# Placing the start of the TensorE block in a 256-slot instruction block from the first iteration, and moving one down projection

## What was changed

The alignment is made before `take_in(n)` of every step from n = 0, and its place is slot 104 of 256 where it was slot 42 of 128. In iteration 51 (STEPS + 3) `down(46)` is issued after `hidden(47, 0)`, where it stood ahead of `turn_normal(47)`. In iteration 52 `down(47)` follows `hidden(47, 2)` as before.

```diff
-BLOCK, SLOT = 128, 42
+BLOCK, SLOT = 256, 104
...
-            def align_block(n):
-
-                if live(n - DEEP):
-                    t.addr_align(BLOCK, offset=SLOT, max_nops=0)
+            def align_block():
+
+                t.addr_align(BLOCK, offset=SLOT, max_nops=0)
...
                 if live(n):
-                    align_block(n)
+                    align_block()
...
-                if live(n - 5):
+                if live(n - 5) and n < STEPS + 3:
                     freed((s_xl, n), (s_hm[2], n - 5))
                     down(n - 5)
...
                     hidden(n - 4, 0)
+                if live(n - 5) and n >= STEPS + 3:
+                    freed((s_xl, n), (s_hm[2], n - 5))
+                    down(n - 5)
```

## The computation

```python
def attn_layer(x, Wqkv, qs, ksc, Wo):
    q, k, v = jnp.split(x @ Wqkv, 3, -1)        # 16 heads of 64
    q = l2norm(q) * qs; k = l2norm(k) * ksc      # then rotary tables on q and k
    out = local_attention(q, k, v)               # windows of 32 that see themselves and the one before
    return out @ Wo
def ffn_layer(x, g, bln, W1, b1, W2, b2):
    hg = norm(x) * g + bln @ W1 + b1
    a, gate = jnp.split(hg, 2, -1)
    return a * gelu(gate) @ W2 + b2
for i in range(6):
    x = attn_layer(shift_tokens(x), ...) + x
    x = ffn_layer(shift_tokens(x), ...) + x
```

## The kernel as it stood

| what | value |
|---|---|
| time, median of 3 runs (lowest, highest) | 1537.56 us (1534.16, 1537.81) |
| the profiled execution: its own time, its span | 1533.61 us, 1531.8 us |
| TensorE, ScalarE, VectorE, GpSimd busy | 97%, 90%, 87%, 81% of the span |
| granted TensorE clock, whole span | 0.994 |
| instruction queue q8 | 217 packets, 3.56 MB |
| 60 to 90 us: TensorE, VectorE, GpSimd busy | 23.65, 28.04, 28.22 us |
| 90 to 120 us: TensorE, VectorE, GpSimd busy | 26.81, 25.51, 23.84 us |
| 1500 to 1532 us: TensorE busy, granted clock | 20.52 us, 0.78 |
| TensorE idle and put down to "issue", whole span | 5.5 us in 5 waits |

### Profiler output for the unedited kernel

How to read it: one execution, slowest core, us unless ns; L and a number is a source line. 1 busy time by engine, 2 the same in 40 slices (tenths; PEclk the granted TensorE clock), 3 DMA queues, 4 the chain that set the end, 5 groups by cost and what they waited for, 6 DMA issues and landing times.

```text
span 1531.8 us, 66396 instructions
## 1 busy us (share of the span) xinstructions
PE 1480.4 (97%) x26320; PEld 1278.3 (83%) x26320; DVE 1327.0 (87%) x2365; ACT 1381.5 (90%) x2647; POOL 1242.3 (81%) x1213
## 2 busy tenths in 40 slices
PE   6689999999999999999999999999999999999996
PEld 5568888888888888888888888888888888888885
DVE  6789998898989888988988898988889898889872
ACT  4578999999999999999999999999999999999996
POOL 5588888878888888888888888888888888887861
PEclk9999999999999999999999999999999999999998
DMA  6111221212121211222121213111121211111120
GB/s 181 36 44 44 54 54 51 53 35 57 48 61 52 67 39 42 61 58 62 45 59 34 54 48 80 51 49 49 35 53 42 63 35 48 37 47 44 40 53 19
DMA packets 96161, 79.89 MB, mean 52 GB/s; under 512 B 66282, under 2 KB 79598, under 8 KB 95854
## 3 DMA queue, kind: packets, MB, share of 16 engines
q1 hardware_dynamic: 94990, 75.34, 18.8%
q10 hardware_dynamic: 864, 0.26, 0.1%
HBM read 17.91 MB, written 1.05 MB: 12 GB/s over the span
## 4 chain that ended last, share of the span: by engine, by line
PE 91%; issue 4%; ACT 2%; DVE 2%; POOL 1%; DMA 0%; ACTq 0%; DVEq 0%; POOLq 0%
PE bank L1075 73%; PE bank L1190 11%; PE bank L1228 5%; PE bank L1160 1%; PE bank L1262 1%; DVE n L904 0%; DMA rot<-in_b_v 0%; ACT L611 0%; POOL rot L459 0%; ACT ot L691 0%; DVE es L935 0%; DVE parts L894 0%; DVE am L828 0%; ACTq L545 0%; POOL w_lo L446 0%
## 5 line engine op out<-in xcount | busy, mean ns | idle before, releaser
L459 POOL TENSOR_TENSOR rot<-parts 128x512 f32<-128x512 f32 x384 | 493.5, 1286 | 204.9 <-DVE parts L894 204.9
L894 DVE TENSOR_TENSOR parts<-bank,rtab 128x1024 f32<-128x1024 f32 x384 | 465.5, 1213 | 0.4 <-POOL rot L459 0.3
L470 POOL TENSOR_TENSOR rot<-rot,rnorm 128x512 f32<-128x512 f32 x384 | 391.0, 1046 | 0.4 <-DVE rnorm L920 0.4
L1075 PE MATMUL bank<-w_hi,x_hi 128*128 128x512 f32 x576 | 266.6, 463 | 7.4 <-DVE parts L894 4.9
L904 DVE TENSOR_REDUCE n<-sq 128x8 f32<-128x512 f32 x384 | 255.6, 667 | 18.6 <-ACT sq L622 18.6
L622 ACT ACTIVATE sq<-bank 128x512 f32<-128x512 f32 x384 | 231.3, 602 | 38.4 <-PE bank L1075 31.0
L684 ACT ACTIVATE pz<-bank 64x512 f32<-64x512 f32 x384 | 225.8, 588 | 3.8 <-PE bank L1228 0.4
L1075 PE MATMUL bank<-w_hi,x_lo 128*128 128x512 f32 x576 | 228.5, 397 | 0.0
L1075 PE MATMUL bank<-w_lo,x_hi 128*128 128x512 f32 x576 | 228.0, 396 | 0.0
L476 POOL TENSOR_TENSOR es<-es,r 128x512 f32<-128x512 f32 x192 | 200.5, 1045 | 28.3 <-DVE r L946 28.2
L1190 PE MATMUL bank<-ident,rot 128*128 128x128 f32 x1536 | 220.4, 276 | 2.3 <-POOL rot L470 1.8
(11 more groups left out here) (86 smaller groups left out, 2799.9 us busy)
## 6 DMA issues: line engine op xcount, KB each, us to landing
vb<-v SPq DMA_DIRECT2D x96, 384.0 KB, 4.0
w_new<-in_Wqkv SPq DMA_DIRECT2D x36, 256.0 KB, 4.0
vb<-v SPq DMA_DIRECT2D x48, 128.0 KB, 2.6
w_o<-in_Wo SPq DMA_DIRECT2D x12, 256.0 KB
xin<-x_tok SPq DMA_DIRECT2D x48, 64.0 KB, 2.1
xs<-x_tok SPq DMA_DIRECT2D x48, 64.0 KB, 2.0
xin<-x_tok SPq DMA_DIRECT2D x48, 56.0 KB, 3.0
xs<-x_tok SPq DMA_DIRECT2D x48, 56.0 KB, 3.1
```

The costliest lines, as they stand in the source:

```text
L459: g.tensor_tensor(rot[:, i * CH:(i + 1) * CH].rearrange(halves, z=2, c=HD), parts[:, b:b + CH].rearrange(halves, z=2, c=HD), parts[:, b + ...
L470: g.tensor_tensor(c, c, over(r, CHH, DH), ALU.mult).then_inc(s_sc[i], 1)
L894: d.tensor_tensor(parts[:, b:b + 2 * CH].rearrange("p (w h c) -> p w h c", w=2, c=DH), heads(bank[QK_BANK[i]][:, :]).unsqueeze(1).to_broad ...
L1075: return t.matmul(o, l, r, start=start, stop=stop, skip_group_check=True)
```

## On the chip

The edit hardly moved the run time (-0.29%).

| | before | after |
|---|---|---|
| median of 7 runs (lowest, highest) | 1537.81 us (1533.15, 1538.38) | 1531.31 us (1528.87, 1533.22) |
| ratio, 95% interval | | 0.9971 (0.996 to 0.9982) |
| the profiled execution: its own time, its span | 1533.61, 1531.8 us | 1530.7, 1528.9 us |
| instruction queue q8 | 217 packets | 242 packets |

The kernel became 0.29% faster, 4.5 us of 1537.8, with an interval of 2.8 to 6.2 us. That figure comes from the ratio in the table, which is not the quotient of the two medians: these lie 6.5 us apart. The profiled execution of before was one of its quick ones, so the two profiles differ by less, 2.9 us.

A forecast was written before the change was run, and what follows sets the result against it. The prediction took TensorE to bound the full pipeline, 29.84 of 30 us busy. Fill 3.5 us less, full pipeline 0 and drain 0 gave 1537.6 - 3.5 = 1534 us, range 1529 to 1541.

The forecast's parts named there:

- A block of instructions lay wholly inside the scores and was used up before the next arrived.: Fill, iterations 2 and 3: a 256-slot block inside the scores ran out early, giving stalls of 1.77, 1.61 and 1.44 us.
- The new place puts the boundary inside each scores stretch, with slower work in both blocks, and this takes away up to 4.8 us.: Fill: slot 104 of 256 from iteration 0 sets the boundary inside each scores stretch, removing up to 4.8 us of stalls.
- VectorE and GpSimd, 28 of 30 us busy, take back 1.3 us as waits for them.: Fill, 60 to 90 us: some of the 4.8 us returns as waits for these busy engines, leaving 3.5 us.
- The full pipeline stays at 30.0 us an iteration.: Full pipeline: padding branched over across a block boundary costs nothing, with over 4 us of work in the block before: 0.
- The rival that the branch leaves what is already fetched: Full pipeline: each of 43 iterations stalls, even 0.3 us each giving 1547 us; a slower kernel was given 0.15.
- The moved down projection loses 1 us at the low clock and gains 1.5 us at the full one, taken as 0.: Drain: first hidden product about 2 us sooner, the second behind the down projection and VectorE's bank read; net 0.

## Afterwards

### Why the prediction was right, and which of its steps missed

The main cause of the gain is where the boundary between two instruction blocks falls in the local scores while the pipeline fills. The whole change measured 0.9971 of the time before (0.996 to 0.9982), about 4.5 us. That place is where the alignment puts the start of each iteration's block of TensorE instructions, slot 104 of 256 where it was slot 42 of 128, and it also holds in the first five iterations, which were not aligned before. The alignment without the moved down projection measured 0.9971 too; the new place in the first five iterations alone 0.998 (0.997 to 0.999); the new place from the sixth iteration on alone 0.9995 (0.9987 to 1.0004); the moved down projection alone 1.0005 (0.9993 to 1.0017). The forecast was 3.5 us less, 1534 us; measured were 1531.31 against 1537.81 us in the medians.

*A block of instructions lay wholly inside the scores and was used up before the next arrived.* Right for the stalls of before, and shown three ways. Half a step's scores are 136 matmuls with as many weight loads, more than one block of 256. With the alignment put to slot 8, so that only 8 slots stand in a block ahead of the scores, the full pipeline stalled in each of its 43 iterations, 1.29 us on average, and the kernel took 1602 us in one run. With slot 42 of 128 from the first iteration, the stalls came in the three scores for which the count of slots gave a boundary near the end (120, 114 and 106 of 128 matmuls done) and in no other of the fill, and nothing was gained, 0.9995 (0.9985 to 1.0006). The trace of before has the arrival itself: TensorE ran dry at 83.7 us, the next 16 KB packet of the instruction queue began at 83.11 us and took 1.10 us, and the matmuls came back at 85.45 us. By the count of slots the stream had entered its current block at about 82.1 us, so from there to the first use of the next block lie about 3.3 us, an estimate; scores use up 256 slots in less than half of that.

The Trainium skill, in "Runtime: NRT & Kernel Launch", section "Instruction fetch mechanics", says that an engine's instructions are refilled in 16 KiB blocks of 256 and that the next is fetched while the current one runs. The trace agrees: 217 packets of 16 KB, and 242 after. The same section holds this fetch to be hidden behind the issue of instructions; here it is hidden in projections and transposes, and in the scores it is not, with waits of up to 2.3 us, and there the measurement decides.

*The new place puts the boundary inside each scores stretch, with slower work in both blocks, and this takes away up to 4.8 us.* This step missed. The second and the third of the stalls of before went. The first stayed, at 1.85 us, with the boundary after 109 of 128 matmuls instead of 125. Slow work in its block was not what it lacked: by the count of slots TensorE was in that block from about 80.7 us, some 3 us ahead of the scores, and yet the next packet began only at 84.95 us. In both kernels TensorE first waited 0.83 to 0.84 us for VectorE's `parts`, and the packet began 1.0 to 1.1 us after the mask matmuls behind that wait (83.95 us; before, the masks at 82.04 and the packet at 83.11 us). The matmuls came back 3.36 us after these masks, and before 3.41 us. So what ended this stall kept step with the end of that wait and not with the boundary; why the packet comes so late there is open. Another stall came in two of the three kernels with the new fill, 0.81 and 0.53 us, after 83 of 128 matmuls. There the packet was late: in the trace after it began at 123.11 us and took 1.36 us, where it was needed at about 125.2 us. With the alignment alone, the same instructions up to there, it began at about 120.6 us and nothing stalled; what decides this is open too. The waits put down to issue in the scores of the fill fell from 4.8 us to 2.7 us, so by 2.1 us and not 4.8.

*VectorE and GpSimd, 28 of 30 us busy, take back 1.3 us as waits for them.* This missed the other way. The waits for VectorE's `parts` were 5.8 us before and 5.3 us after. What came on top goes with the clock. In the three kernels with the fill of before whose first two stalls were 1.8 to 2.2 us each (the down projection moved alone, the new place from the sixth iteration on, and slot 8), TensorE was granted 0.57 to 0.59 of its clock from 102 to 106 us, so partly the 1.2 GHz level; with the new fill it was 1.00. From the third to the fourth take-in these three took 31.4 to 31.7 us, the new fill 26.0 to 26.3 us. The profiled execution of before had stalls of 1.77 and 1.61 us and no low clock there, and took 29.5 us. Its two stalls between these take-ins make 3.05 us of its distance of 3.2 to 3.5 us from the new fill; of the further 2 us in the slower three, longer stalls are up to 0.5 us and the clock, by this estimate, the rest. In all, the sixth take-in stood at 168.3 to 169.9 us in the three kernels with the new fill, and at 170.3 to 173.4 us in the four with that of before. The two profiled executions of before and after differ by only 0.3 us there: that of before kept a full clock over more of the fill (0.91 granted from 50 to 70 us, against 0.74 after), and after had the stall of 0.81 us. The gain in the fill is therefore read from the timed runs and from the stretch between two take-ins, not from this pair. That stalls lower the clock is what these traces go together with; no run held the stalls and changed the clock alone.

The forecast of 3.5 us and the measured 4.5 us are near each other in part by luck: one step took 4.8 us of stalls for gone where 2.1 us went, the other gave back 1.3 us where nothing was given back and, by the estimate above, some 2 us came on top.

*The full pipeline stays at 30.0 us an iteration.* Right. The branch goes over more than a hundred slots into the next block in each iteration and cost nothing that can be seen: mostly 30.00 to 30.02 us between take-ins on both sides, 29.84 us of 30 busy on both. The rival that the branch leaves what is already fetched, so that each of the 43 iterations stalls (1547 us), did not come true. The Trainium skill, in the same section of "Runtime: NRT & Kernel Launch", says that a taken branch stalls if its target lies outside the two blocks that are held; here the target is the next block, with over 4 us of work in front of it, an estimate by the count of slots, and the trace shows no stall, which agrees. With the old place a trace held none to two late blocks in the full pipeline, with 30 of 128 matmuls left (in that of before two intervals between take-ins were 30.37 and 30.65 us); with the new place the scores had none. The kernel with the new place from the sixth iteration on puts that at no more than 2 us.

*The moved down projection loses 1 us at the low clock and gains 1.5 us at the full one, taken as 0.* Right in its sum, and half of it is shown. The first hidden product of the last step did start sooner, 4.68 us after the hidden product ahead of it where it was 6.93 us, and the second then waited for VectorE as forecast. Moved alone it measured 1.0005 (0.9993 to 1.0017). At the low clock its loss is seen: from the hidden product ahead of the stretch to the last down projection it took 16.1 us moved (granted clock 0.62), and 15.2 us where it was left in place (0.58). With a clock of 1.00 until the last down projection a kernel that left it in place took 11.9 us, and no moved one had such a drain, so the gain at full clock was not seen. The clock of the drain (11.9 to 15.2 us with the same order of work) moves the time by more than this edit.

### What to carry to other kernels

Where an unrolled engine program has a dense run of very short instructions, look in the timeline for a wait put down to "issue" with a few of the run left, and count slots from the last known boundary; move the run so that each 256-slot block holds some microseconds of slow work beside its share of it. Here that took away two stalls of three and brought a shorter one in two of three traces; the one behind a wait for another engine stayed, though its block held about 3 us of slower work, so look at each stall again afterwards. Do this for the fill and the drain of a software pipeline separately, since their iterations have other lengths than the steady one: the old place, kept for 43 iterations, had late blocks of 0.5 us at most there, while the fill without it had three stalls. Check an edit of a few microseconds by the time of a fixed instruction in several traces, since the clock in the fill and the drain moves single runs by as much.

### What the runs showed of the hardware

In the first stall of before, a block of TensorE's instructions was ready about 3.3 us after the one before it was entered (an estimate from the matmuls back at 85.45 us and the count of slots, which puts the entry at about 82.1 us), though the packet itself takes 0.9 to 1.7 us on its DMA engine. This is no fixed time: in the same stall after the change it was some 6.6 us (80.7 to 87.31 us), as the packet began so late. The first use came 1.24 us after the packet's end in before and 1.4 us after it in the kernel after (packet from 84.95 us, 0.93 us long, matmuls again at 87.31 us).

Branching over some 140 slots (1280 less about 1140 in use, by the count) into the next block, once in 30 us, showed no cost: 29.84 us of 30 busy with it and without. It shows in the queue alone: 242 packets for 217.

One VectorE add of 128x256 (`acc`, L981) took 1.69 us in the drain of before and 0.45 us at the same point after, with GpSimd at work on `rot` from 0.1 us behind its start in both. In before the scores behind it began after a wait of 1.20 us. It was also 1.7 us with the new place from the sixth iteration on and with slot 8, and 0.45 us with the down projection alone and in the other three, so it follows neither edit. It is 1.2 us of the 2.9 us between the two profiles, and no part of the explained gain. What decides it was not tried. These are the VectorE timeline's rows, first of before, then of after:

```profile
1467.51 1.69 DVE L981 TENSOR_TENSOR acc<-acc,x_tok 128x256 f32<-128x256 f32 x1
```

```profile
1465.98 0.45 DVE L981 TENSOR_TENSOR acc<-acc,x_tok 128x256 f32<-128x256 f32 x1
```
